# Setup loads of a two-stage cross-attention kernel: host layout by partition, another order of loads and of setup steps

**Profile.** The page is one execution under the profiler, slowest core; times in us unless marked ns, Lnnn a source line. Parts: engine busy times, 40 slices in busy tenths (PEclk is TensorE's granted clock), DMA queues, the critical chain, the costliest instruction groups (busy, mean ns, idle before and its releaser), DMA issues.

```text
span 402.9 us, 8209 instructions
## 1 busy us (share of the span) xinstructions
PE 383.6 (95%) x2688; PEld 355.4 (88%) x2688; DVE 294.7 (73%) x643; ACT 313.7 (78%) x1367; POOL 289.7 (72%) x285
## 2 busy tenths in 40 slices
PE   6999999999999999999999999999999999999973
PEld 5686979999999989999999889999999899999872
DVE  5573778787777687868886777778787687877852
ACT  2365666999988658998979569999978579999861
POOL 8185168679965896688955895789847975799654
PEclk9999999999999999999999999999999999999987
DMA  6982991116450170236340351253530502122000
GB/s 201 398 279 75 339 271 61 63 66 151 139 194 13 54 258 13 64 113 167 128 154 2 92 219 33 107 123 93 167 115 2 202 16 64 63 84 83 15 26 28
DMA packets 29580, 47.71 MB, mean 118 GB/s; under 512 B 10465, under 2 KB 22626, under 8 KB 29538
## 3 DMA queue, kind: packets, MB, share of 16 engines
q1 hardware_dynamic: 28816, 46.45, 35.7%
q10 hardware_dynamic: 722, 0.74, 0.5%
HBM read 40.44 MB, written 6.74 MB: 117 GB/s over the span
## 4 chain that ended last, share of the span: by engine, by line
PE 73%; ACT 10%; DVE 7%; DMA 3%; POOL 3%; SPq 2%; issue 1%; POOLq 0%; DVEq 0%
PE bank L338 21%; PE bank L339 20%; PE bank L340 20%; PE bank L502 8%; DMA fs<-in_wv 3%; ACT attn L671 2%; ACT fs L702 2%; ACT g_hi L652 2%; PE bank L448 1%; PE bank L366 1%; POOL xrow L1099 1%; ACT pt_hi L691 1%; POOL fs L1085 1%; PE bank L402 1%; DVE stats L959 1%
## 5 line engine op out<-in xcount | busy, mean ns | idle before, releaser
L702 ACT ACTIVATE fs<-fs,negmax 128x77 f32<-128x77 f32 x512 | 179.2, 357 | 16.8 <-DVE negmax L927 12.3
L1085 POOL TENSOR_TENSOR fs<-fs,rsum 128x616 f32<-128x616 f32 x64 | 78.0, 1219 | 57.2 <-DVE rsum L938 57.2
L702 ACT ACTIVATION_READ_ACCUMULATOR fs<-fs,negmax 128x1 f32 x512 | 100.2, 196 | 0.0
L338 PE MATMUL bank<-vo_hi,pt_hi 128*128 128x256 f32 x320 | 93.2, 291 | 0.0
L1079 POOL TENSOR_TENSOR fs<-fs,rb 128x1232 f32<-128x1232 f32 x32 | 91.0, 2851 | 0.0
L339 PE MATMUL bank<-vo_lo,pt_hi 128*128 128x256 f32 x320 | 90.2, 282 | 0.0
L340 PE MATMUL bank<-vo_hi,pt_lo 128*128 128x256 f32 x320 | 90.0, 281 | 0.0
L922 DVE SCALAR_TENSOR_TENSOR fs<-fs,bank 128x462 f32<-128x462 f32 (+1 forms) x96 | 55.5, 579 | 31.7 <-PE bank L340 29.5
L338 PE MATMUL bank<-g_hi,x1T_hi 128*128 128x462 f32 (+1 forms) x192 | 71.8, 374 | 0.0
L339 PE MATMUL bank<-g_lo,x1T_hi 128*128 128x462 f32 (+1 forms) x192 | 67.1, 349 | 0.0
L340 PE MATMUL bank<-g_hi,x1T_lo 128*128 128x462 f32 (+1 forms) x192 | 66.9, 348 | 0.0
(11 more groups left out here) (146 smaller groups left out, 726.3 us busy)
## 6 DMA issues: line engine op xcount, KB each, us to landing
fs<-in_fside SPq DMA_DIRECT2D x32, 616.0 KB, 4.1
xT_sb<-in_xT SPq DMA_DIRECT2D x4, 1024.0 KB, 6.9
out<-work SPq DMA_DIRECT2D x32, 128.0 KB, 1.8
rb<-rb_rows SPq DMA_DIRECT2D x4, 616.0 KB, 5.1
xrow<-in_x SPq DMA_DIRECT2D x4, 512.0 KB, 5.4
xrow<-in_x SPq DMA_DIRECT2D x4, 384.0 KB, 3.2
blk_v_hi<-vh_parts SPq DMA_DIRECT2D x8, 154.0 KB, 4.7
blk_v_lo<-vh_parts SPq DMA_DIRECT2D x8, 154.0 KB, 4.9
```

The source lines that it names most:

```text
L338: mm(dst, a_hi, b_hi, start=start, stop=False)
L702: ins = nc.scalar.activation(e, e, ACT.Exp, bias=negmax[:, s % 2, h:h + 1], accum_out=sums[:, s % 2, h:h + 1])
L1085: g_.tensor_tensor(p, p, rsum[:, s % 2, h0:h1].unsqueeze(2).broadcast_to([P, h1 - h0, KEYS]), ALU.mult).then_inc(probs_ready, 1)
```

**Starting point.**

| what | value |
|---|---|
| median time | 404.01 us |
| the profiled execution: time / span | 404.73 / 402.9 us |
| busy share PE / DVE / ACT / POOL | 95 / 73 / 78 / 72% |
| chain that ended last | PE 73%, ACT 10%, DVE 7%, DMA 3%, POOL 3%, SPq 2% |
| longest single DMA on that chain | `fs<-in_wv`, 3% of the span |
| DMA packets | 29,580, of them 22,626 under 2 KB |

**Reference program.**

```python
# stage 0, per batch b (x: 4x1024x256, ctx: 4x77x256)
q = x @ Wq.T + bq;  k = ctx @ Wk.T + bk;  v = ctx @ Wv.T + bv
out = softmax(q @ k.T) @ v
s   = out @ W1.T + b1 + out @ W2.T + b2 + out @ W3.T + b3
x1  = gamma * out * sigmoid(s) + x
# stage 1, 16 heads of 64; fside: 4x16x1024x77
qh = x1 @ wq + bq1;  kh = ctx @ wk + bk1;  vh = ctx @ wv + bv1
w  = softmax(qh @ kh.T / 8 + fside + fside)
y  = (w @ vh) @ wo + bo + x1
return layernorm(y) * ln_g + ln_b
```

**Modification.** The host lays wk0, wq0, wv0, w1 to w3, wqT, wo, the context and x out so that the rows of one partition follow each other, and joins some of them into one array; each is loaded as one row per partition (x in pieces of several tiles). xT and the first norm rows move behind other transfers; the setup fills kT0, m, rb0, vT0, vvs in this order. The bias rows go to 77 partitions in place of 128, into a lent part of xT_sb, and bo and the norm rows have semaphores of their own.

```diff
-    x_v = x.rearrange("(b t p) d -> p b t d", b=NB, t=TILES)
+    x_v = x.rearrange("p (b t d) -> p b t d", b=NB, t=TILES)
...
+        wk0_sb = rb1[:, DC * AK:DC * AK + DC * D].rearrange("p (c n) -> p c n", c=DC)
...
+        bias_rows = xT_sb[0:KEYS, 0, 0:3 * D].rearrange("p (r d) -> p r d", r=3)
...
-        SETUP = ([("kT0", i, "act") for i in range(DC)] + [("vT0", i, "dve") for i in range(DC)]
-                 + [("m", i, "act") for i in range(DC)] + [("rb0", 0, "dve")] + [("vvs", b, "dve") for b in range(NB)]
+        SETUP = ([("kT0", i, "act") for i in range(DC)] + [("m", i, "act") for i in range(DC)] + [("rb0", 0, "dve")]
+                 + [("vT0", i, "dve") for i in range(DC)] + [("vvs", b, "dve") for b in range(NB)]
                  + [("kh", j, "act") for j in range(PAIRS)]
...
-            sp.dma_start(cT_sb, cT.rearrange("(c p) n -> p c n", p=P)).then_inc(ld_ctx, 16)
-            sp.dma_start(wk0_sb, wk0T.rearrange("(c p) n -> p c n", p=P)).then_inc(ld_wk0, 16)
-            sp.dma_start(wv0_sb, wv0T.rearrange("(c p) n -> p c n", p=P)).then_inc(ld_wv0, 16)
-            sp.dma_start(wq0_sb, wq0.rearrange("(c p) n -> p c n", p=P)).then_inc(ld_wq0, 16)
-            for i, w in enumerate((w1T, w2T, w3T)):
-                sp.dma_start(w123[:, i, :].rearrange("p (c n) -> p c n", c=DC), w.rearrange("(c p) n -> p c n", p=P)).then_inc(ld_w123, 16)
+            sp.dma_start(rb1[:, 0:DC * AK + DC * D], ctx_wk0).then_inc(ld_ctx_wk0, 16)
+            sp.dma_start(work[:, DC * D:3 * DC * D], wqv0).then_inc(ld_wqv0, 16)
+            sp.dma_start(xrow[:, 0:3 * DC * D], w123).then_inc(ld_w123, 16)
             sp.dma_start(wk_sb, wk.rearrange("(c p) n -> p c n", p=P)).then_inc(ld_wk, 16)
             sp.dma_start(wv_sb, wv.rearrange("(c p) n -> p c n", p=P)).then_inc(ld_wv, 16)
-            load_xT(0)
-            sp.dma_start(wqT_sb[:, :, :], wqT.rearrange("(c p) n -> p c n", p=P)).then_inc(ld_w1, 16)
+            sp.dma_start(wqT_sb[:, :, :].rearrange("p c n -> p (c n)"), wqT).then_inc(ld_w1, 16)
+            sp.dma_start(ln_gb[:, :, :], rows[R_LNG:R_LNB + 1, :].partition_broadcast(P)).then_inc(ld_ln, 16)
             sp.wait_ge(w_lo_ready, 2)
             for c in range(DC):
-                sp.dma_start(wo_raw[:, c, :].rearrange("p (k n) -> p k n", n=D),
-                             wo[c * (HEADS * DK // DC):(c + 1) * (HEADS * DK // DC), :].rearrange("(k p) n -> p k n", p=P)).then_inc(ld_wo, 16)
+                sp.dma_start(wo_raw[:, c, :], wo[:, c * HEADS * DK:(c + 1) * HEADS * DK]).then_inc(ld_wo, 16)
+            sp.wait_ge(*evacuated(FILL_OF["vvs", NB - 1]))
+            load_xT(0)
             sp.wait_ge(wsum_ready, 2)
             sp.wait_ge(su_filled, FILL_OF["rb0", 0] + 1)
             for g in range(len(X_PIECES)):
...
-                pe.wait_ge(ld_ctx, 16)
-                loads = {"kT0": (ld_wk0, 16), "vT0": (ld_wv0, 16), "m": (ld_wq0, 16)}
+                loads = {"kT0": (ld_ctx_wk0, 16), "m": (ld_wqv0, 16)}
...
-            act.dma_start(bias_rows, rows[R_B1:R_B3 + 1, :].partition_broadcast(P)).then_inc(ld_vec, 16)
-            act.dma_start(bo_sb[ONE_ROW:ONE_ROW + 1, :], bo).then_inc(ld_vec, 16)
-            act.dma_start(ln_gb[:, :, :], rows[R_LNG:R_LNB + 1, :].partition_broadcast(P)).then_inc(ld_vec, 16)
+            act.dma_start(bias_rows, rows[R_B1:R_B3 + 1, :].partition_broadcast(KEYS)).then_inc(ld_vec, 16)
+            act.dma_start(bo_sb[ONE_ROW:ONE_ROW + 1, :], bo).then_inc(ld_bo, 16)
...
-                    if what == "rb0":
+                    if what == "vvs" and n == 0:
                         sums_of_weights()
                         dve.wait_ge(cT_hi_ready, 1)
                         v.tensor_tensor(cT_lo, cT_sb, cT_hi, ALU.subtract).then_inc(cT_lo_ready, 1)
...
+    def rows_of(w):
+        return w.reshape(-1, P, w.shape[1]).transpose(1, 0, 2).reshape(P, -1)
```

More of the change, by code:

```diff
@@ L68, with build @@
 R_B1, R_B2, R_B3, R_LNG, R_LNB = range(5)
-def build(nc, x, xT, cT, fside, wq0, wk0T, wv0T, w1T, w2T, w3T, wqT, wk, wv, wo, cols, rows, bo, gamma, ident_in, out, rb_dram, v_dram):
-    x_v = x.rearrange("(b t p) d -> p b t d", b=NB, t=TILES)
+def build(nc, x, xT, ctx_wk0, wqv0, w123, fside, wqT, wk, wv, wo, cols, rows, bo, gamma, ident_in, out, rb_dram, v_dram):
+    x_v = x.rearrange("p (b t d) -> p b t d", b=NB, t=TILES)
     xT_v = xT.rearrange("(c p) n -> p c n", p=P)
@@ L140, in build @@
         wv_sb = fs_slots[:, DC:2 * DC, 0:HEADS * DK]
-        w123 = xrow[:, 0:3 * DC * D].rearrange("p (w n) -> p w n", w=3)
+        w123_sb = xrow[:, 0:3 * DC * D].rearrange("p (w n) -> p w n", w=3)
         wsum = attn[:, 0:DC * D]
@@ L146, in build @@
         cT_hi, cT_lo = (t[:, :, :].rearrange("p i n -> p (i n)")[:, 0:DC * AK].rearrange("p (c n) -> p c n", c=DC) for t in (aT_hi, aT_lo))
-        wk0_sb = work[:, 0:DC * D].rearrange("p (c n) -> p c n", c=DC)
-        wv0_sb = work[:, DC * D:2 * DC * D].rearrange("p (c n) -> p c n", c=DC)
-        wq0_sb = work[:, 2 * DC * D:3 * DC * D].rearrange("p (c n) -> p c n", c=DC)
+        wk0_sb = rb1[:, DC * AK:DC * AK + DC * D].rearrange("p (c n) -> p c n", c=DC)
+        wq0_sb = work[:, DC * D:2 * DC * D].rearrange("p (c n) -> p c n", c=DC)
+        wv0_sb = work[:, 2 * DC * D:3 * DC * D].rearrange("p (c n) -> p c n", c=DC)
         vvs_raw = [work[0:KEYS, 3 * DC * D:3 * DC * D + BANK], work[0:KEYS, 0:BANK]]
         kT0 = [xrow[:, 3 * DC * D:3 * DC * D + AK], attn[:, DC * D + P:DC * D + P + AK]]
-        vT0 = [blk_k[:, 3 * D:3 * D + AK], rb1[:, DC * AK + DC * P:DC * AK + DC * P + AK]]
+        vT0 = [blk_k[:, c * AK:(c + 1) * AK] for c in range(DC)]
         wo_raw = fs_slots[:, 0:DC, 0:HEADS * DK]
@@ L157, in build @@
         cT_sb = rb1[:, 0:DC * AK].rearrange("p (c n) -> p c n", c=DC)
-        bias_rows = blk_k[:, 0:3 * D].rearrange("p (r d) -> p r d", r=3)
-        bq0_rep = rb1[:, DC * AK:DC * AK + DC * P].rearrange("p (c n) -> p c n", c=DC)
+        bias_rows = xT_sb[0:KEYS, 0, 0:3 * D].rearrange("p (r d) -> p r d", r=3)
+        bq0_rep = work[:, 0:DC * P].rearrange("p (c n) -> p c n", c=DC)
         ps = [ctx.enter_context(nc.psum_tensor(f"bank{i}", [P, BANK], F32)) for i in range(8)]
@@ L169, in build @@
         X1T_IN_S0 = max(i for i in range(TILES) if i % NX == 2)
-        ld_ctx, ld_wk0, ld_wv0, ld_wq0, ld_wk, ld_wv = (sem(f"ld_{n}") for n in ("ctx", "wk0", "wv0", "wq0", "wk", "wv"))
+        ld_ctx_wk0, ld_wqv0, ld_wk, ld_wv = (sem(f"ld_{n}") for n in ("ctx_wk0", "wqv0", "wk", "wv"))
         ld_w123, ld_cols, ld_ident, ld_vec, ld_w1 = (sem(f"ld_{n}") for n in ("w123", "cols", "ident", "vec", "w1"))
+        ld_bo, ld_ln = sem("ld_bo"), sem("ld_ln")
         f_loaded = [sem(f"f_loaded{i}") for i in range(SLOTS)]
@@ L663, in bo_row @@
                 act.wait_ge(bo_ready, 1)
-                act.wait_ge(ld_vec, 64)
+                act.wait_ge(ld_bo, 16)
                 copy(vo_hi[ONE_ROW:ONE_ROW + 1, CH - 1, :], bo_sb[ONE_ROW:ONE_ROW + 1, :]).then_inc(bo_hi_ready, 1)
@@ L837, in setup @@
                         v.tensor_scalar(vvs_raw[n % 2][:, 0:D], ps[i % 8][0:KEYS, 0:D], small[0:KEYS, 0:1], None, ALU.mult).then_inc(vvs_chain, 1)
-                        v.tensor_tensor(vvs_raw[n % 2][:, D:2 * D], ps[i % 8][0:KEYS, D:2 * D], bias_rows[0:KEYS, 0, :],
+                        v.tensor_tensor(vvs_raw[n % 2][:, D:2 * D], ps[i % 8][0:KEYS, D:2 * D], bias_rows[:, 0, :],
                                         ALU.add).then_inc(su_dve, 1)
@@ L847, in sums_of_weights @@
             def sums_of_weights():
-                dve.wait_ge(ld_w123, 48)
-                v.tensor_tensor(wsum, w123[:, 0, :], w123[:, 1, :], ALU.add).then_inc(vvs_chain, 1)
+                dve.wait_ge(ld_w123, 16)
+                v.tensor_tensor(wsum, w123_sb[:, 0, :], w123_sb[:, 1, :], ALU.add).then_inc(vvs_chain, 1)
                 dve.wait_ge(vvs_chain, 1)
-                v.tensor_tensor(wsum, wsum, w123[:, 2, :], ALU.add).then_inc(wsum_ready, 1)
-                dve.wait_ge(ld_vec, 64)
+                v.tensor_tensor(wsum, wsum, w123_sb[:, 2, :], ALU.add).then_inc(wsum_ready, 1)
+                dve.wait_ge(ld_vec, 32)
                 v.tensor_scalar(small[:, 0:1], small[:, 0:1], 0.5, None, ALU.mult).then_inc(vvs_chain, 1)
@@ L959, in ln_stats @@
                 v.bn_stats(stats[:, :], yt).then_inc(y_stats, 1)
-                dve.wait_ge(ld_vec, 64)
+                dve.wait_ge(ld_ln, 16)
                 dve.wait_ge(y_stats, t + 1)
@@ L1004, in head @@
                         dve.wait_ge(bo_hi_ready, 1)
-                        dve.wait_ge(ld_vec, 64)
+                        dve.wait_ge(ld_bo, 16)
                         v.tensor_tensor(vo_lo[ONE_ROW:ONE_ROW + 1, CH - 1, :], bo_sb[ONE_ROW:ONE_ROW + 1, :],
@@ L1199 @@
     chunks = [v.reshape(-1, P).T for v in (l0["bk"], l0["bv"], l0["bq"], l1["bq"], l1["bk"], l1["bv"])]
+    def rows_of(w):
+        return w.reshape(-1, P, w.shape[1]).transpose(1, 0, 2).reshape(P, -1)
     arrays = {
```

(9 more changed lines are left out.)

**Outcome.** The edit cost 1.0% of the run time.

The changed kernel took 408.01 us (median of 4 runs, 407.62 to 408.15) against 404.06 before: a ratio of 1.0104, 95% interval 1.0083 to 1.0125. It is slower by 4 us where 4.6 us less had been forecast.

What follows compares the result with a forecast made beforehand. The prediction took TensorE to bound the last 300 us and wv's landing, with the chain behind it, the setup; wv landing 4.6 us earlier gave 404.0 - 4.6 = 399.4 us, with 8 chances in 10 for 397.2 to 402.0.

Steps and rivals of the forecast that it cites:

- What bounds the setup: In the first 31 us: one serial chain, wv's landing, its cast, value tables, keys, then the scores' bias row at 31.22.
- wv's landing: Setup transfers: wv lands at 13.4 to 16.1 us, say 15, instead of 19.57, which is 4.6 us earlier.
- The assumed rate of 395 GB/s from 2.5 us on: Setup loads: 4.3 MB, with up to 1.0 MB of wqT between, move at about this rate until wv lands.
- The step that failed: Setup behind wv: GpSimd's split of wk moves too, so the chain should keep its length; 404.0 - 4.6 gives 399.4.
- the part of the chain whose length the forecast kept: Setup behind wv's landing: ScalarE's cast, value tables between ScalarE and VectorE, key evacuation; length expected unchanged.
- The strongest other side that was named: Setup: early rate stays, wqT slips in, wv gains a microsecond, xT delays energies; near 403.5 us; within 0.5% had 0.11.

**Why the prediction was wrong.**

**The main cause.** The change moves VectorE's sums (gate weights, bias rows, low part of the context) behind two more steps of TensorE, m and rb0, while the earlier arrival of wk moves GpSimd's split of wk and wv (the subtractions that give their low parts) forward, onto them. Each of four VectorE operations then waits out about one half of the split: they take 10.6 us instead of 2.3, and the first stage-1 key waits with them until 25.9 us instead of 20.6. With only the sums put back ahead of rb0 and all the rest of the change kept, the kernel took 401.9 us, 0.9963 of before; with only the sums moved so in the kernel before, 408.5 us, 1.0118 of before. With the split held back until the sums were done they took 2.3 us again, and the kernel 402.7.

**What bounds the setup: right before, wrong after.** The forecast took the chain to be the landing of wv and what follows it: the cast of its high part, the value tables, the keys. That chain got shorter at its head, but another one, through VectorE's sums, had only about 3 us of slack (low part of the context ready at 17.57 us before, first key at 20.62), and the change turned it into the longest. ScalarE had wv's high part at 18.1 us and then stood 8.46 us. With the sums put back ahead of rb0, too, the chain of waits does not pass through wv: TensorE works without a gap from the value tables at 15.95 us to the bias row of the scores at 28.86.

**wv's landing: right in direction, too large in size.** 4.6 us were forecast and 3.5 came (cast of wv from 19.60 to 16.09). The assumed rate of 395 GB/s from 2.5 us on was not held: the slice from 7.5 us on moved 169 GB/s, and up to the landing the slices average about 340 GB/s (an estimate from their sum).

**The step that failed** is the sentence that the split of wk on GpSimd moves too, so that the chain behind wv keeps its length. The split did move, by 3.5 us, but VectorE's sums did not: they began at 14.39 us instead of 14.47, because VectorE now copies rb0 and vT0 first, and these come behind m and rb0 on TensorE. The gate weights were there by 9.15 us (issue at 1.65, landing 7.5 us later), and VectorE sat idle for 2.75 us until 11.86. VectorE's timeline, the first sum before, then the rb0 copy and the first sum after:

```profile
14.47 0.69 DVE L849 TENSOR_TENSOR attn<-xrow 128x512 f32<-128x512 f32 x1 [0.57 <-DMA xrow<-in_w3T]
```

```profile
11.86 0.48 DVE L828 COPY rb<-bank 128x308 f32<-128x308 f32 x1 [2.75 <-PE bank L386]
...
14.39 0.68 DVE L846 TENSOR_TENSOR attn<-xrow 128x512 f32<-128x512 f32 x1
```

**Why an operation of 0.4 us became one of 2.5.** Beside the split, operations with both inputs in SBUF stretch to just behind the end of the GpSimd instruction then running: 0.41 to 2.50, 0.80 to 2.89. One with an input in PSUM does not (0.41 us during the split, in the kernel with the sums put back), nor a scaling of a single column (0.14). The Trainium skill, page "SBUF — State Buffer", section "SBUF: two separate sides", states this: VectorE and GpSimd share a port pair that is "an exclusive lock, not a bandwidth split", and a VectorE operation with two SBUF inputs needs it against a GpSimd operation that reads SBUF. The traces agree, with those numbers. A single input is no safeguard by itself: in the changed kernel a 64x8 copy within SBUF took 3.30 us beside GpSimd's memsets, and the next one of the same size, right behind them, 0.17. In such a trace the loss does not show as waiting: it is counted as VectorE's busy time, and the chain of waits lists VectorE, not GpSimd.

**The kernel before paid this price as well, in another place.** There the low parts of the value tables, on the chain behind wv, ran beside the split; in the changed kernel they run when it is over. One of them in VectorE's timeline before, then after:

```profile
24.25 1.99 DVE L862 TENSOR_TENSOR vvs_lo<-work,vvs_hi 77x512 fp32r<-77x512 f32 x1
```

```profile
28.73 0.68 DVE L859 TENSOR_TENSOR vvs_lo<-work,vvs_hi 77x512 fp32r<-77x512 f32 x1
```

So the part of the chain whose length the forecast kept held waits for the split; the two low parts on the chain before count 1.28 and 1.92 us, about 1.8 us (an estimate) above their length with GpSimd idle.

**The clock.** TensorE had no work for 4.08 us (13.9 to 18.0) in the changed kernel; from 18 to 21 us its granted clock was 0.50, the 1.2 GHz level, from 24 us on 1.00 again, and the value tables took 7.2 us instead of 4.5. There it cost next to nothing: they ended at 25.2 and the keys waited for VectorE until 25.9. Extra matmuls in those idle 4 us raised the mean clock from 0.983 to 0.991 and left seven of ten runs at 407.9 to 408.3. With the split held back, where VectorE no longer holds up the keys, the clock did cost: the value tables, at 0.50 from 18 to 20 us, took 6.2 us and stood on the chain.

**The strongest other side that was named** (wv gains only 1 us, and xT holds up the energies) did not happen: the energies started 3.4 us late, no more than the bias row of the scores ahead of them (3.45).

**How much of the forecast was there.** With the sums out of the split's way the change is worth 1.7 us by medians (403.61 to 401.9), where 4.6 had been forecast. In that kernel's trace wv's cast begins 3.0 us earlier than in the trace before and the bias row of the scores 2.4 us earlier; 1.6 us of VectorE's wait for the late bias rows stood on TensorE's way to the value tables. The changed kernel as it is shifts between 403.0 and 408.05 us over its ten later runs on one chip. The two traces of it tie this to sums and split starting within 2 us of each other: where the split began 0.27 us behind the first sum, all four operations were caught (408.07), where it began 1.44 us behind, two (403.48). What each other run caught is not shown.

**What to carry to other kernels.**

When a transfer is made earlier, list every engine that it releases, GpSimd too, and ask which operations elsewhere will now run beside it; an engine off the chain of waits can stretch one on it. Put VectorE operations with two SBUF inputs where GpSimd is idle, or hold GpSimd back by one wait: its split, held back by 3.1 us, still left the kernel at 402.7 us here. Then look at what the moved work meets next: here it was the low parts of the value tables. If a kernel's times spread over 1%, look for two starts that lie within a microsecond or two of each other.

**What the runs showed of the hardware that was not expected.**

- Beside the split VectorE and GpSimd alternate, one instruction each: although GpSimd's four halves stood ready back to back, exactly one VectorE operation got in behind each. So each operation caught lasts about one GpSimd instruction (2.5 to 2.9 us, beside halves of 2.6 to 2.8 us for 128x1024 in fp32), however short it is by itself; GpSimd itself lost little (5.38 us for two halves instead of 4.71). Beside memsets this did not hold every time: the copy of 3.30 us began at 5.63 us, and it did not get in between two memsets at 6.9 us, but ended only behind the second (8.91).
- A small transfer on a second queue can be late: the bias rows (231 KB), issued by ScalarE at 2.1 us, were there only at 12.8 us (the end of VectorE's wait for them in the kernel with the sums put back), beside the 4 MB up to wv that SyncE had issued in long rows from 0.7 us on. The changed kernel hid this, since VectorE came to them later.
